# Taking four samples instead of two through each stage, with the narrow attentions as one 16-step pipeline

### Which function is being tuned?

```python
# layers 0 and 3, attention ("narrow"): 16 heads of 8 features over 77 context rows
q = layernorm(x) @ Wq + bq; k = ctx @ Wk + bk; v = ctx @ Wv + bv
a = softmax(q k^T / sqrt(8)); x = x + tanh(g) * (a v @ Wo + bo)
# layer 0 ffn: 8 experts, top 2          layer 3 ffn: product with a matrix given by its spectrum
# layer 1 attention: a masked self-attention of 16 heads of 32 ("self"), then one over the context ("wide")
# layer 1 ffn: 16 experts, top 4, and a shared one
# layer 2 attention: one head of 128     layer 2 ffn: three layers of +1/-1 weights
```

### Which lines change?

`PAIR` becomes 4 and the loop is gone: every block is run for all samples before the next one. The narrow blocks take all four samples in one block of 16 steps. The lead-in of samples 0 and 1 stands ahead of the steps; that of samples 2 and 3 is cut into pieces that stand between the steps (`side`). The PSUM bank of these pieces (ring R) is bank 6, so that ring O of a narrow block has one bank instead of two. The keys go from SBUF to SBUF in 12 transfers, without DRAM. All other blocks run twice in a row on two samples each (`block_..._half`), with the same instructions as before, apart from these: sums and values of the narrow and wide attentions contract over the 77 keys instead of 128 rows, which drops the memsets of their weights buffers, and the weights of experts 1 are loaded and split (ScalarE, GpSimd) at the start of that block instead of in the set-up block.

```diff
-PAIR = 2
+PAIR = 4
+HALF = 2
...
-        self.O = Ring([one(4), one(6)], self.sem("O_full"), self.sem("O_free"))
+        self.O = Ring([one(4)] if narrow else [one(4), one(6)], self.sem("O_full"), self.sem("O_free"))
+        if narrow:
+            self.R = Ring([one(6)], self.sem("R_full"), self.sem("R_free"))
...
+    def vector(self, v, ch, side):            # class Attend, used by the narrow blocks
+        for i in range(self.units):
+            for piece in self.scores(i + 2):
+                self.vector_max(v, piece)
+            if i + 2 < len(self.steps):
+                self.vector_negate(v, ch, i + 2)
+            side(v, i)
+            if self.divided(i) is not None:
+                self.vector_divide(v, self.divided(i))
...
+            def side(pe, i):                  # block_narrow, TensorE
+                u, m = att.steps[i]
+                if m == 2 and u + 2 < PAIR:
+                    lead.tensor(pe, u + 2)
+                if m == 3 and u + 2 < PAIR:
+                    query(u + 2)
+                if m == 2 and u:
+                    out(u - 1)
...
+            def side(v, i):                   # block_narrow, VectorE
+                u, m = att.steps[i]
+                if m == 0 and u + 2 < PAIR:
+                    lead.vector_apply(v, u + 2)
+                if m == 1 and u + 2 < PAIR:
+                    key_blocks(u + 2)
+                if m == 2 and u + 2 < PAIR:
+                    lead.vector_lo(v, u + 2)
+                if m == 3 and u + 2 < PAIR:
+                    query(u + 2)
+                if m == 2 and u:
+                    out(u - 1)
...
-            g.memset(t.p[:, :, :, :], 0.0).then_inc(s_zero, 1)
...
+            if h == 0:                        # experts 1, ScalarE, ahead of the turn
+                for k in range(2):
+                    a.wait_ge(s_raw[k], 16)
+                    a.activation(core.we[1][:, cut[k]], raw[:, cut[k]], ACT.Copy).then_inc(s_wh, 1)
+            if h == 0:                        # experts 1, GpSimd
+                for k in range(2):
+                    g.wait_ge(s_wh, k + 1)
+                    g.tensor_tensor(core.we[0][:, cut[k]], raw[:, cut[k]], f32(core.we[1][:, cut[k]]), ALU.subtract)\
+                        .then_inc(s_wl, 1)
```

More of the change, by code:

```diff
@@ L340, in product_rows, with __init__, tiles, rows @@
     return pe.matmul(out, core.nh[:, u, tok], core.W(w, 0, a, b), start=False, stop=True)
+class Lead:
+    def __init__(self, b, name, src, ring):
+        self.b, self.core, self.name, self.src, self.ring = b, b.core, name, src, ring
+        self.s_st = b.sem(name + "_st")
+        self.s_mv = b.sem(name + "_mv")
+        self.s_var = b.sem(name + "_var")
+        self.s_rstd = b.sem(name + "_rstd")
+        self.s_n = b.sem(name + "_n")
+        self.s_hi = b.sem(name + "_hi")
+    def tiles(self, u):
+        return range(NT * u, NT * u + NT)
+    def rows(self, u):
+        return self.core.n[:, NT * (u % 2):NT * (u % 2) + NT, :]
+    def vector_stats(self, v, u):
+        c = self.core
+        a = slice(NT * u, NT * u + NT)
+        for t in self.tiles(u):
+            ins = v.bn_stats(c.st[:, t, :], self.src[:, t, :])
+        ins.then_inc(self.s_st, 1)
+        v.wait_ge(self.s_st, u + 1)
+        for t in self.tiles(u):
+            ins = v.bn_aggr(c.mv[:, t, :], c.st[:, t, :])
+        ins.then_inc(self.s_mv, 1)
+        v.wait_ge(self.s_mv, u + 1)
+        v.tensor_scalar(c.ve[:, a], c.mv[:, a, 1], EPS, None, ALU.add).then_inc(self.s_var, 1)
+    def gpsimd(self, g, u):
+        c = self.core
+        a = slice(NT * u, NT * u + NT)
+        g.wait_ge(self.s_var, u + 1)
+        g.tensor_tensor(c.rstd[:, a], c.ve[:, a], c.K("half", 0, NT), ALU.pow).then_inc(self.s_rstd, 1)
+    def vector_apply(self, v, u):
+        c = self.core
+        v.wait_ge(self.s_rstd, u + 1)
+        for i, t in enumerate(self.tiles(u)):
+            ins = v.tensor_scalar(self.rows(u)[:, i, :], self.src[:, t, :], c.mv[:, t, 0:1], c.rstd[:, t:t + 1],
+                                  ALU.subtract, ALU.mult)
+        ins.then_inc(self.s_n, 1)
+    def tensor(self, pe, u):
+        pe.wait_ge(self.s_n, u + 1)
+        bank = self.ring.fill(pe, (self.name, u))
+        for i in range(NT):
+            mm = pe.transpose(bank[:, i * P:(i + 1) * P], self.rows(u)[:, i, :], self.core.K("ident"))
+        mm.then_inc(self.ring.full, 1)
+    def scalar_hi(self, a, u):
+        bank = self.ring.read(a, (self.name, u))
+        a.activation(self.core.nh4[:, u, :], bank, ACT.Copy).then_inc(self.s_hi, 1)
+    def vector_lo(self, v, u):
+        bank = self.ring.read(v, (self.name, u))
+        v.wait_ge(self.s_hi, u + 1)
+        v.tensor_tensor(self.core.nl4[:, u, :], bank, f32(self.core.nh4[:, u, :]), ALU.subtract)\
+            .then_inc(self.ring.free, 1)
+    def ready(self, pe, u):
+        self.ring.done(pe, (self.name, u))
@@ L367, in __init__ @@
         self.slots = 3 if self.own else 8 if self.narrow else 4
-        self.steps = [(u, m) for u in range(PAIR) for m in range(4)]
+        self.steps = [(u, m) for u in range(HALF) for m in range(4)]
         self.units = len(self.steps) * self.nkt
@@ L467, in key_blocks @@
         s, _ = CST["kblock"]
-        for u in range(PAIR):
+        for u in range(HALF):
             eng.wait_ge(self.s_k[u], 16 * 3)
@@ L556, in sync @@
                 ones(sp)
-            for u in range(PAIR if self.narrow else 1):
+            for u in range(HALF if self.narrow else 1):
                 self.sync_keys(sp, u)
@@ L925, in block_narrow @@
     L = f"L{layer}"
-    with ExitStack() as mem, Block(core, f"{L}x", attention=True) as b:
+    core.half(None)
+    with ExitStack() as mem, Block(core, f"{L}x", "narrow") as b:
         sb = core.sb(mem, b.name + "_")
[L928 to L931, removed]
+        t = narrow_tensors(sb)
+        lead = Lead(b, "lead", core.x, b.R)
+        att = Attend(b, "att", "narrow", t, (D // H) ** -0.5)
         if load:
@@ L934, in block_narrow @@
             cn = sb("ctx_norm", [NK, PAIR, NC])
[L935 to L938, removed]
+            cnorm = Norm(b, "cnorm", raw, cn, parts=NK, tiles=2 * HALF, base=PAIR * NT)
+        s_ld = [b.sem(f"load{u}") for u in range(PAIR)]
+        s_ctx = b.sem("load_ctx")
+        s_raw = b.sem("load_raw")
+        s_khi = b.sem("k_hi")
+        s_kd = b.sem("k_landed")
+        s_qhi = b.sem("q_hi")
         s_xb = b.sem("xb")
@@ L941, in block_narrow, with q_landed, query, out @@
         s_ones = b.sem("ones")
-        D_ = b.D
+        def q_landed(eng, u):
+            for n in range(4 * u, 4 * u + 4):
+                eng.wait_ge(att.s_q[n % att.slots], 48 * (n // att.slots + 1))
         @b.block.tensor
         def _(pe):
[L946 to L966, removed]
+            def query(u):
+                lead.ready(pe, u)
+                bank = b.R.fill(pe, ("q", u))
+                product(pe, core, bank, L + "q", u).then_inc(b.R.full, 1)
+            def out(u):
@@ L967, in out @@
                 b.O.done(pe, att.sums(4 * u + 3))
-                bank = D_.fill(pe, ("o", u))
+                bank = b.D.fill(pe, ("o", u))
                 for i in range(NT):
                     tok = slice(i * P, i * P + P)
-                    mm = pe.matmul(bank[:, tok], t.ot[:, u, tok], core.F(L + "o"), start=True, stop=True)
-                mm.then_inc(D_.full, 1)
-            att.tensor(pe, lambda pe: None, out)
+                    mm = pe.matmul(bank[:, tok], t.ot[:, u % 2, tok], core.F(L + "o"), start=True, stop=True)
@@ new lines, in out @@
+                mm.then_inc(b.D.full, 1)
+            if load:
+                pe.wait_ge(s_ctx, 16)
+            bank = b.R.fill(pe, "k")
+            pe.matmul(bank[:, 0:PAIR * NKE], core.X(L + "k"), core.ctxp.rearrange("p u n -> p (u n)"), start=True, stop=True)\
+                .then_inc(b.R.full, 1)
+            bank = b.D.fill(pe, "v")
+            for u in range(PAIR):
+                mm = pe.matmul(bank[0:NK, u * P:u * P + P], core.ctxp[:, u, 0:NK], core.X(L + "v"), start=True, stop=True)
@@ new lines, in _ @@
+            mm.then_inc(b.D.full, 1)
+            for u in range(2):
+                lead.tensor(pe, u)
+                query(u)
+            def side(pe, i):
[6 more added lines that the diff above has]
+                    out(u - 1)
+                if i == 8 and load:
+                    pe.wait_ge(cnorm.s_n, 2)
+                    bank = b.R.fill(pe, "ctx")
+                    for u in range(PAIR):
+                        mm = pe.transpose(bank[0:NC, u * P:u * P + NK], cn[:, u, :], core.K("ident", 0, NK, NK))
+                    mm.then_inc(b.R.full, 1)
@@ new lines, in _, with query, side @@
+            b.D.done(pe, "v")
+            att.tensor_begin(pe)
+            att.tensor(pe, side)
+            out(PAIR - 1)
+        @b.block.scalar
+        def _(a):
+            def query(u):
+                bank = b.R.read(a, ("q", u))
+                if u >= 2:
```

(121 more changed lines are left out.)

613 lines of the change are left out of this document (415 added, 198 removed).

### What does the profiler show before the change?

One profiled execution on the slowest core, in us unless ns is written; L12 is line 12 of the kernel. 1 busy time (PEld: TensorE's weight loads), 2 busy tenths in 40 slices (PEclk: granted clock), 3 DMA queues, 4 the chain that ended last, 5 costly groups with the idle time before them and its releaser, 6 DMA issues. The chain is left out here.

```text
span 1659.1 us, 19662 instructions
## 1 busy us (share of the span) xinstructions
PE 1241.0 (75%) x6824; PEld 796.4 (48%) x6824; DVE 1012.1 (61%) x2425; ACT 634.1 (38%) x1058; POOL 438.9 (26%) x336
## 2 busy tenths in 40 slices
PE   4678947999738769776748797589986595696766
PEld 3347733444426356554333575344435453575633
DVE  3648986776456445456454599767755564544663
ACT  2444422665414422132516344236562253221333
POOL 0225520444321410002130454104451233000021
PEclk9679967999867778776858699679997577795867
DMA  5220019331027000001020200554300630000020
GB/s 178 49 77 1 1 47 270 77 77 39 0 77 210 6 15 1 1 11 43 6 53 25 77 1 1 152 165 115 77 1 5 197 92 0 15 1 4 8 48 13
DMA packets 58734, 92.72 MB, mean 56 GB/s; under 512 B 16522, under 2 KB 21914, under 8 KB 57994
## 3 DMA queue, kind: packets, MB, share of 16 engines
q1 hardware_dynamic: 58634, 91.44, 19.7%
HBM read 56.99 MB, written 28.13 MB: 51 GB/s over the span
## 5 line engine op out<-in xcount | busy, mean ns | idle before, releaser
L615 DVE TENSOR_REDUCE s_score_max<-banks 128x1 f32<-128x512 f32 x256 | 166.1, 686 | 56.8 <-PE banks L600 56.2
L285 POOL TENSOR_TENSOR rstd<-var_eps,consts 128x4 f32<-128x4 f32 (+1 forms) x60 | 58.6, 986 | 480.8 <-DVE var_eps L267 480.8
L677 ACT ACTIVATE s_weights<-banks 128x512 f32<-128x512 f32 x256 | 140.1, 594 | 99.7 <-PE banks L667 98.7
L309 PE MATMUL banks<-consts,x_norm 128*128 128x128 f32 x176 | 44.7, 411 | 157.8 <-DVE x_norm L292 154.7
L693 POOL TENSOR_TENSOR s_masked<-s_weights,consts 128x512 f32<-128x512 f32 x64 | 81.9, 1280 | 236.2 <-ACT s_weights L677 236.2
L600 PE MATMUL banks<-s_k_stack,q_stack 96*128 96x512 f32 x256 | 116.6, 467 | 9.3 <-DVE s_score_max L615 6.4
L1193 POOL TENSOR_TENSOR e_gate_sigmoid<-e_gate_sigmoid,e_gate_clipped 128x512 f32<-128x512 f32 x64 | 95.1, 1488 | 76.5 <-ACT e_gate_sigmoid L1181 76.5
L667 PE MATMUL banks<-q_stack,s_k_stack 104*128 104x512 f32 x256 | 114.3, 458 | 0.2
L309 PEld LDWEIGHTS banks<-consts,x_norm 128*128 128x128 f32 x176 | 29.4, 205 | 175.6 <-DVE x_norm L292 169.4
L330 PE MATMUL banks<-normT_hi,w_hi 128*128 128x512 f32 x164 | 83.4, 509 | 19.7 <-DVE normT_lo L321 10.9
L315 ACT ACTIVATE normT_hi<-banks 128x512 fp32r<-128x512 f32 x44 | 26.0, 595 | 159.0 <-PE banks L309 159.0
(11 more groups left out here) (357 smaller groups left out, 3065.1 us busy)
## 6 DMA issues: line engine op xcount, KB each, us to landing
q_stack<-qk_scratch SPq DMA_DIRECT2D x84, 256.0 KB, 4.4
qk_scratch<-s_weights SPq DMA_DIRECT2D x64, 256.0 KB, 3.2
s_k_stack<-qk_scratch SPq DMA_DIRECT2D x48, 256.0 KB, 6.4
qk_scratch<-w_proj_parts SPq DMA_DIRECT2D x32, 256.0 KB, 6.0
e_w_raw<-in_w SPq DMA_DIRECT2D x8, 512.0 KB, 4.6
q_stack<-L0x_proj_parts SPq DMA_DIRECT2D x48, 64.0 KB, 2.0
w_q_stack<-qk_scratch SPq DMA_DIRECT2D x12, 256.0 KB, 4.6
q_stack<-L3x_proj_parts SPq DMA_DIRECT2D x48, 64.0 KB, 2.0
```

The lines of the kernel that those rows point to most:

```text
L309: mm = pe.transpose(bank[:, t * P:(t + 1) * P], self.core.n[:, NT * u + t, :], self.core.K("ident"))
L615: ins = v.tensor_reduce(self.t.mx[:, n % 2, t, lane:lane + 1], bank, AX, ALU.max)
L677: a.activation(self.t.p[0:self.keys, i % 3, lane, :], bank[0:self.keys, :], ACT.Exp, scale=self.scale)\
```

### How long did it take before?

| what | value |
|---|---|
| median of 3 runs | 1658.18 us (1656.16 to 1659.45) |
| span of the profiled execution | 1659.1 us, 19662 instructions |
| TensorE busy | 1241.0 us (75%) |
| VectorE busy | 1012.1 us (61%) |
| ScalarE busy | 634.1 us (38%) |
| GpSimd busy | 438.9 us (26%) |
| set-up block | 0 to 35.2 us |
| first pair, then second pair | 35.5 to 843.3 us, 843.6 to 1659 us |

### What did the forecast say?

TensorE was taken to bound the narrow steps, with chains of waits in lead-in and end. Narrow layers save 52 us, wide blocks 5, set-up and experts 1 cancel: 57 us less, 1601 us, between 1584 and 1620.

### Did it help?

Change in run time: +1.8%.

The changed kernel takes 1688.83 us (median of 4 runs, 1681.64 to 1695.53) against 1657.17 us for the kernel before: a ratio of 1.0182, 95% interval 1.0149 to 1.0215. It is 1.8% slower.

What follows compares the result with a forecast made beforehand.

Steps and rivals of the forecast that it cites:

- Eight more steps add 8 x 4.01 = 32 us per layer: Narrow blocks: the eight added steps follow each other every 4.01 us, as before, adding 32 us per layer.
- 114 and 113 us forecast: Narrow blocks of layers 0 and 3: forecast lengths of the single four-sample blocks, together 52 us less than 279 us.
- The wide block loses its memset, 5 us: Wide blocks: the dropped memset saves an estimated 2.4 us a pair, 5 us.
- 3 us of stall at each of three boundaries, 9 us: Narrow blocks, between samples: values wait for the single value bank, 3 us at each of three boundaries, 9 us.
- One lead-in and one end per layer: Narrow blocks: one block per layer instead of two pairs leaves one lead-in and one end; no separate size given.
- A lead-in cut to 23 and 21 us by the lost memset: Narrow blocks: without the 5.22 us memset the lead-in takes 23 us in layer 0, 21 us in layer 3.
- Set-up and experts 1: Set-up block loses about 4 us of load and split; experts 1 gains as much, waiting for the load on ScalarE.
- The strongest way to be slower: Narrow steps: VectorE's and ScalarE's added pieces break the pipeline, 6 us a step, 1665 us; chance of slower 0.03.

### Why was the prediction wrong?

The prediction was 1601 us, a gain of 57 us; the kernel became 32 us slower (1688.83 against 1657.17).

**The main cause: with the contraction over 77 rows instead of 128, TensorE stayed at 1.2 GHz for much of these steps.** The change narrowed the sums and values matmuls of the narrow and wide attentions from 128 rows, 51 of them zeros, to the 77 real keys. With the 128 rows put back alone, the changed kernel took 1630.65 us instead of 1688.83. With the 77 rows put alone into the kernel before, not one instruction more or less, its runs took 1715.50 to 1762.35 us instead of 1658.79. In the changed kernel 24 us of steps run at 1.2 GHz with TensorE busy in all 24.00 us of them; in the kernel before such steps ran at 2.4 GHz with TensorE busy in 23.67 of 24.00 us. The Trainium skill, page "TensorE: Matmul & The Clock Gate", section "Part 1: The HAM clock gate (the "warmup" mystery)", says that the gate follows how busy TensorE has recently been, and names an idle stretch as what closes it. The two clock levels are in this trace; but the matmuls, their order and their columns were the same in the two kernels that differ in rows alone, so busy time as such does not explain the difference here. The rows do, and they do it by leaving the clock down rather than by pulling it down: with 77 rows and the sample boundaries mended, the steps of layer 0 ran at 0.50 from 64.5 to 119 us and at 1.00 from 120.4 to 157 us, and the rise between them stands at pieces of 128 rows.

Step by step:

- **"Eight more steps add 8 x 4.01 = 32 us per layer": the step that failed.** The pace of 4.01 us was read from steps that ran at the full clock with 128 rows, and was carried over to all 16 steps with 77. In the changed kernel the first steps, at the lower clock, stood 7.3 to 8.6 us apart, and the two narrow blocks took 145.9 and 144.1 us against 114 and 113 us forecast; with 128 rows put back alone they took 128.5 and 122.9 us. The prediction took the narrower contraction as a mere way to drop a memset and gave it no price on TensorE.
- **"The wide block loses its memset, 5 us" in all.** The sign was wrong: with 77 rows the two wide blocks went from 146.7 and 149.4 us to 158.6 and 159.0 us, for the same reason. With 128 rows, and the zeros written by ScalarE instead of GpSimd's large memset, they took 144.8 and 147.4 us, so the gain that was meant is about 4 us of the two.
- **"3 us of stall at each of three boundaries, 9 us": the mechanism was right, the size was not.** The values of a new sample did wait for the single bank: 7.1 us at the first boundary, 12.1 us over the three of layer 0 and as much in layer 3. At the first, GpSimd's 4.54 us bias addition, which waits for the norms of all four samples, ran ahead of the inversion; the prediction did not follow that queue. A second bank and the bias in two parts were tried together only, so the share of each is open. In the changed kernel with 128 rows the eight values matmuls behind the first wait took 1.94 us instead of 1.06: the clock had fallen, and that was paid for after the wait too. Mending the boundaries alone gave 31.2 us with 77 rows, 19.3 us with 128, against the 18 us that the forecast charged for both layers. That a boundary costs more with 77 rows fits steps that do not bring the clock up again.
- **One lead-in and one end per layer: held. A lead-in cut to 23 and 21 us by the lost memset: did not hold.** In the changed kernel the first exponent product stood 28.6 us after the start in layer 0 and 25.3 us in layer 3; before it was 29.0 and 25.1 us. The memset was gone, but VectorE took the first maxima 4.5 us after the scores were ready, behind the statistics of the fourth sample, those of the context and key blocks. With 128 rows and mended boundaries together the lead-ins took 31.0 and 24.7 us, the narrow blocks 118.6 and 113.1 us against 114 and 113 us forecast, and the kernel 1611.32 us against 1601. That the blocks came so near is in part luck: the lead-ins were longer than forecast, by 8 and 4 us, and the steps and the end about 4 us shorter in each.
- **Set-up and experts 1: held in sign, smaller in size.** Set-up went from 35.3 to 32.1 us (4 us less forecast), the first half of experts 1 from 71.8 to 73.6 us (4 us more forecast).
- **The strongest way to be slower** was put at 1665 us by VectorE's and ScalarE's pieces breaking the pipeline in every step. The size of a step was near what happened, the reason was not: TensorE was busy for all of the 24 us of slow steps that were looked at.

### What carries over to other kernels?

When a matmul's contraction is cut to its real rows, look at the granted clock before and after: here the 51 rows of zeros cost TensorE no time, with them it came up to 2.4 GHz, and cutting them cost 58 us. A pace read from a trace holds for the clock that it was read at, so check first that the change leaves alone what brought the clock up. When an instruction leaves a lead-in, add up what the engine that it held up now has to do there. And before a buffer goes from two banks to one, follow the whole queue of every engine on the way to its release, GpSimd's included.

### What did the runs show of the hardware?

- **Fewer rows, the same matmul time.** At the full clock the eight sums matmuls of a step spread over 1.23 us with 128 rows (kernel before) and over 1.23 us with 77 (changed kernel). The Trainium skill, page "TensorE: Matmul & The Clock Gate", section "LDWEIGHTS (loading the stationary operand)", says of the weight load that its time follows the columns and not the contraction. The trace agrees: the first six loads of such a step took 0.15 us with either (from 86.44 us in the kernel before, from 94.50 us in the changed kernel). For the matmuls it shows the like; the five that follow the first three before, and all eight after:

```profile
86.65 1.02 PE L702 MATMUL banks<-L0x_weights,consts 128*32 128x512 f32 x5
```

```profile
94.50 0.63 PE L524 MATMUL banks<-L0x_weights,consts 77*32 77x512 f32 x3
...
94.71 1.02 PE L524 MATMUL banks<-L0x_weights,consts 77*32 77x512 f32 x5
```

- **A full queue at half clock.** From 66 to 90 us of the changed kernel TensorE was busy for 24.00 of 24.00 us and was granted 0.50 of its clock; with the 77 rows alone in the kernel before it was 35.80 of 35.80 us. Zeros in the added rows were enough to change this. Steps with 77 rows also ran at 1.00, for 36.6 us, once the clock was up. Which number of rows would do, and whether their place matters, was not tried.
- **GpSimd and VectorE side by side.** While GpSimd's 4.54 us addition and the inversion behind it ran, VectorE's negation of 128x16 maxima took 2.05 us (from 97.21 us of the changed kernel) and the four key blocks 2.66 us (from 100.40); away from GpSimd's work the same operations took 0.18 us (from 93.19) and 1.25 us (from 70.67). The maxima that VectorE took from PSUM beside the same addition (from 96.31) needed 0.86 us, as elsewhere.
